# A selective-scan kernel: the product with C moves to GpSimd, and the decay factors are stored as fp16

### What does this kernel compute?

```python
delta = softplus(xp[..., -1:] * w_dt + b_dt)
dA  = exp(delta[..., None] * A)                      # [b, l, 2048, 16]
dBx = (delta * xc)[..., None] * B_in[:, :, None, :]
def step(h, inp):
    dA_t, dBx_t, C_t = inp
    h = dA_t * h + dBx_t
    y_t = jnp.einsum('bdn,bn->bd', h, C_t)
    return (h, y_t)
y = ys + D_param * xc
y = y * silu(z)
out = y @ W_out.T
```

### What was edited?

dA is stored as fp16 instead of float32. `hc` becomes two buffers, used by tiles in turn. The product of `hc` with `crep` is taken out of VectorE's program and put into GpSimd's: VectorE marks `hcr` after its copy out of `hc`, then waits for `yc` and goes on with the adds. GpSimd does the products of tiles 0 to 6 between its two halves of vv (behind the transfers of the layer-norm output and of the next x), and those of tiles 7 to 15 behind the second half. Only behind tile 15 does its program reach the next iteration's wait for `xpev`, the bounce of `bcsb`, and `brep`, `crep` and `dtrep`.

```diff
-    dA = [tsb(f"dA{j}", [P, 8 * T], F32) for j in range(3)]
+    dA = [tsb(f"dA{j}", [P, 8 * T], FP16) for j in range(3)]
-    hc = tsb("hc", [P, NST * T], BF16)
+    hc2 = [tsb(f"hc{j}", [P, NST * T], BF16) for j in range(2)]
...
+                def emit_yc(dt):
+                    jd = i * NDT + dt
+                    ev.wait(g, f"hcr_{jd}")
+                    if jd >= 2:
+                        ev.wait(g, f"ydt_{(jd - 2) // NDT}_{(jd - 2) % NDT}")
+                    j = g.tensor_tensor(hc2[dt % 2][:], hc2[dt % 2][:],
+                                        crep[par][:], OP.mult)
+                    j = g.drain()
+                    ev.inc(j, "gc", 1)
+                    ev.mark(f"yc_{jd}", "gc")
+
                 vhalf(0)
                 if i > 0:
                     emit_y1st(g, i - 1)
                 if i + 1 < n_iters:
                     emit_xcast(g, i + 1)
+                for dt in range(0, 7):
+                    emit_yc(dt)
                 vhalf(1)
+                for dt in range(7, NDT):
+                    emit_yc(dt)
...
                     jx = v.tensor_copy(
                         scar[:, dt * NST:(dt + 1) * NST],
-                        hc[:].rearrange("p (n t) -> p n t", n=NST)[:, :, T - 1])
+                        hcb[:].rearrange("p (n t) -> p n t", n=NST)[:, :, T - 1])
+                    jx = ev.inc(jx, "vc", 1)
+                    ev.mark(f"hcr_{jd}", "vc")
                     v.drain()
-                    jx = v.tensor_tensor(hc[:], hc[:], crep[par][:], OP.mult)
+                    ev.wait(v, f"yc_{jd}")
+                    jx = v.tensor_add(hcb[:, 0:8 * T], hcb[:, 0:8 * T], hcb[:, 8 * T:16 * T])
                     v.drain()
```

More of the change, by code:

```diff
@@ L763, in _ @@
                         ev.wait(v, f"zsil_{i}_{dt // 8 * 8 + 7}")
-                    jh0 = (i * NDT + dt) * 2
+                    jd = i * NDT + dt
+                    hcb = hc2[dt % 2]
+                    jh0 = jd * 2
                     for nh in range(2):
@@ L789, in _ @@
                         v.drain()
-                        jx = v.tensor_tensor_scan(hc[:, nh * 8 * T:(nh + 1) * 8 * T],
+                        jx = v.tensor_tensor_scan(hcb[:, nh * 8 * T:(nh + 1) * 8 * T],
                                                   dA[jh % 3][:], dbx[0][:],
@@ L797, in _ @@
                         scar[:, dt * NST:(dt + 1) * NST],
-                        hc[:].rearrange("p (n t) -> p n t", n=NST)[:, :, T - 1])
+                        hcb[:].rearrange("p (n t) -> p n t", n=NST)[:, :, T - 1])
+                    jx = ev.inc(jx, "vc", 1)
+                    ev.mark(f"hcr_{jd}", "vc")
                     v.drain()
-                    jx = v.tensor_tensor(hc[:], hc[:], crep[par][:], OP.mult)
+                    ev.wait(v, f"yc_{jd}")
+                    jx = v.tensor_add(hcb[:, 0:8 * T], hcb[:, 0:8 * T], hcb[:, 8 * T:16 * T])
                     v.drain()
-                    jx = v.tensor_add(hc[:, 0:8 * T], hc[:, 0:8 * T], hc[:, 8 * T:16 * T])
+                    jx = v.tensor_add(hcb[:, 0:4 * T], hcb[:, 0:4 * T], hcb[:, 4 * T:8 * T])
                     v.drain()
-                    jx = v.tensor_add(hc[:, 0:4 * T], hc[:, 0:4 * T], hc[:, 4 * T:8 * T])
+                    jx = v.tensor_add(hcb[:, 0:2 * T], hcb[:, 0:2 * T], hcb[:, 2 * T:4 * T])
                     v.drain()
-                    jx = v.tensor_add(hc[:, 0:2 * T], hc[:, 0:2 * T], hc[:, 2 * T:4 * T])
-                    v.drain()
-                    jx = v.tensor_add(hc[:, 0:T], hc[:, 0:T], hc[:, T:2 * T])
+                    jx = v.tensor_add(hcb[:, 0:T], hcb[:, 0:T], hcb[:, T:2 * T])
                     v.drain()
                     jx = v.scalar_tensor_tensor(gtmp[:], xc[par][:, dt * T:(dt + 1) * T],
-                                                dp_sb[:, dt:dt + 1], hc[:, 0:T],
+                                                dp_sb[:, dt:dt + 1], hcb[:, 0:T],
                                                 OP.mult, OP.add)
```

### Where does the old version spend its time?

How to read it: one execution, slowest core, us unless ns; L and a number is a source line. 1 busy time by engine, 2 the same in 40 slices (tenths; PEclk the granted TensorE clock), 3 DMA queues, 4 the chain that set the end, 5 groups by cost and what they waited for, 6 DMA issues and landing times.

```text
span 8062.9 us, 68304 instructions; the slowest of 8 cores (8001.7 to 8062.9 us)
## 1 busy us (share of the span) xinstructions
PE 3676.4 (46%) x18720; PEld 1902.3 (24%) x18720; DVE 4838.7 (60%) x4777; ACT 3235.5 (40%) x8279; POOL 360.4 (4%) x514
## 2 busy tenths in 40 slices
PE   4445353342523425234262342524420277768887
PEld 2213232130321303123031230312310122222222
DVE  1000488888888888888888888888889200000000
ACT  4443354444544445454443544445443122212222
POOL 0010000000000000000000000000000100000000
PEclk9999576675766757666576665756655588888888
DMA  3576242231413214132241322413210333343333
GB/s 83 113 127 143 68 134 68 79 97 45 137 66 82 89 53 125 67 93 89 53 127 62 95 86 57 120 58 102 88 52 13 62 99 100 94 105 99 98 92 93
DMA packets 591441, 708.02 MB, mean 88 GB/s; under 512 B 421359, under 2 KB 421359, under 8 KB 552160
## 3 DMA queue, kind: packets, MB, share of 16 engines
q1 hardware_dynamic: 561024, 608.48, 25.0%
q0 software_dynamic: 30048, 95.17, 6.7%
HBM read 707.33 MB, written 71.84 MB: 97 GB/s over the span
## 4 chain that ended last, share of the span: by engine, by line
DVE 42%; PE 20%; DMA 10%; ACT 10%; issue 5%; DVEq 2%; another core or an unknown queue 1%; ACTq 1%; POOL 0%; POOLq 0%; SPq 0%
DVE hc L790 21%; PE ps_xz L586 6%; PE ps_h L977 6%; DVE dbx L768 6%; DVE hc L800 5%; DMA w_r<-w2T_scr 5%; DMA w1s_r<-win1s_scr 4%; ACT dA L710 4%; PE ps_oB L1009 3%; DVE hc L802 3%; DVE hc L804 2%; DVE gtmp L810 1%; DVE ybuf L814 1%; DVE hc L806 1%; PE ps_h L980 1%
## 5 line engine op out<-in xcount | busy, mean ns | idle before, releaser
L710 ACT ACTIVATE dA<-delta,a_sb 128x256 f32<-128x256 f32 x4096 | 1681.8, 494 | 1671.2 <-DVE hc L790 1663.7
L790 DVE TENSOR_TENSOR_SCAN hc<-dA,dbx 128x2048 bf16<-128x2048 f32 x512 | 2267.6, 4429 | 39.5 <-issue 2.4
L586 PE MATMUL ps_xz<-xT,w1s_r 128*128 128x256 bf16 x8192 | 1066.6, 294 | 407.9 <-ACT xc L663 242.3
L768 DVE TENSOR_TENSOR dbx<-vv,brep 128x2048 bf16<-128x2048 bf16 x512 | 631.8, 1234 | 924.9 <-POOLq L543 780.4
L586 PEld LDWEIGHTS ps_xz<-xT,w1s_r 128*128 128x128 bf16 x8192 | 840.0, 105 | 606.2 <-issue 436.8
L379 PE MATMUL ps_wo<-wout_r,ybuf 128*128 128x512 bf16 x1024 | 415.9, 560 | 1172.7 <-DVE ybuf L814 880.5
L571 PE MATMUL ps_tr<-ident,x_bf 128*128 128x128 bf16 x256 | 68.0, 266 | 1494.0 <-ACT xT L648 1143.0
L602 PE MATMUL ps_xz<-xT,win_r 128*128 128x256 bf16 x2048 | 405.9, 375 | 457.8 <-ACT zsil L671 262.0
L800 DVE TENSOR_TENSOR hc<-hc,crep 128x4096 bf16<-128x4096 bf16 x256 | 586.9, 2292 | 20.2 <-issue 1.3
L1009 PE MATMUL ps_oB<-w_r,h_sb 128*128 128x512 bf16 x2048 | 506.5, 391 | 120.1 <-DMA w_r<-w2T_scr 106.3
L977 PE MATMUL ps_h<-y1T,w1t_sb 128*128 128x512 bf16 x2048 | 491.1, 383 | 11.9 <-DVE su_sb L1095 11.1
(11 more groups left out here) (114 smaller groups left out, 3816.8 us busy)
## 6 DMA issues: line engine op xcount, KB each, us to landing
w1s_r<-win1s_scr SPq DMA_DIRECT2D x256, 1024.0 KB, 5.1
w_r<-w2T_scr SPq DMA_DIRECT2D x512, 256.0 KB, 3.3
win_r<-winT_scr SPq DMA_DIRECT2D x256, 256.0 KB, 3.0
wout_r<-woutT_scr SPq DMA_DIRECT2D x256, 256.0 KB, 3.4
win1s_scr<-p_stage SPq DMA_DIRECT2D x64, 256.0 KB, 2.3
brep<-bc_scr POOLq DMA_DIRECT2D x16, 1024.0 KB, 8.4
crep<-bc_scr POOLq DMA_DIRECT2D x16, 1024.0 KB, 13.2
out<-outsb SPq DMA_DIRECT2D x32, 512.0 KB, 3.8
```

The source lines that it names most:

```text
L586: jx = t.matmul(pst[:], w1s_ring[jj % 2][:, (k4 * NKD + kt) * P:(k4 * NKD + kt + 1) * P], xT[par][:, kt * TE + 1 + k4:kt * TE + 1 + k4 + T ...
L710: jx = s.activation(da_t[:, n8 * T:(n8 + 1) * T], delta[dt % 8][:], AF.Exp, scale=a_sb[:, dt * NST + n:dt * NST + n + 1])
L768: jx = v.tensor_tensor(dbx[0][:].rearrange("p (n t) -> p n t", n=8), vv[par][:, dt * T:(dt + 1) * T].unsqueeze(1) .broadcast_to([P, 8, T]) ...
L790: jx = v.tensor_tensor_scan(hc[:, nh * 8 * T:(nh + 1) * 8 * T], dA[jh % 3][:], dbx[0][:], 0.0, OP.mult, OP.add)
```

### What were the times without the change?

| | |
|---|---|
| time, median of 2 runs | 8105.5 us (8099.4 to 8111.7) |
| the profiled execution's own time | 8065.7 us |
| its span (slowest core) | 8062.9 us |
| VectorE / ScalarE / TensorE / GpSimd busy | 4838.7 / 3235.5 / 3676.4 / 360.4 us |
| VectorE's share of the chain that ended last | 42%, the scan alone (L790) 21%, the product with C (L800) 5% |
| VectorE's first and last dbx (L768) start at | 910.2 and 6281.6 us |
| scan, 512 of 128x2048 | 2267.6 us busy, 4429 ns each |
| product with C, 256 of 128x4096 | 586.9 us busy, 2292 ns each |
| crep, issue to landing | 13.2 us median |

### Did it help?

The kernel now needs 21.1% more time.

The changed kernel takes 9785.4 us (median of 11 runs, 9757.8 to 9835.9) against 8090.7 us for the kernel before (10 runs): ratio 1.211, 95% interval 1.207 to 1.215. It is 1695 us slower, inside the predicted range of 9750 to 10500 us and 315 us under the predicted 10100 us.

A forecast was written before the change was run, and what follows sets the result against it. VectorE was taken to bound the Mamba stage, with GpSimd's product wholly on its path. 8105 + 1740 (6.8 us x 256 tiles) + 250 (iteration ends) = 10095 us; predicted 10100 us, range 9750 to 10500.

The forecast's parts named there:

- product off VectorE: Mamba stage, each tile: the product with C leaves VectorE, saving 2.29 us and about 0.1 us of gap.
- fp16: dA's type in the Mamba stage: brings nothing in the sum; the scan stays at 4.43 us.
- GpSimd's time would lie wholly on the path: Each tile: VectorE waits where the product stood, starting nothing of the next tile despite two `hc` buffers.
- The size of the product: GpSimd's product per tile, 4096 elements at 2.0 to 2.5 ns: 8.3 to 10.1 us, taken as 8.9.
- The handoff: Between VectorE and GpSimd in each tile: 0.3 us for two handoffs.
- The later end of an iteration: Iteration's end: bounce waits behind tile 15's product, delaying layer norm statistics; 17 us in each of 15 iterations, 250 us.
- the strongest case against the forecast: Scan and GpSimd product: fp16 halves the scan, bf16 product about 4.5 us, total 7840 us; faster by over 2%: 0.02.
- the starting time: Time of the kernel before, to which the forecast added its costs: 8105 us.

### Why was the prediction right?

The sum was: product off VectorE, 2.4 us per tile won; GpSimd's product in its place, 8.9 us, and 0.3 us of handoff; a later end of each iteration, 17 us in 15 iterations; fp16, nothing; 10095 us in all. Measured were 9785.4 us, 1.211 times the 8090.7 us of the kernel before (1.207 to 1.215).

**Main cause.** VectorE sets the Mamba stage's time, and the change replaces 2.29 us of its work per tile by 7.92 us of GpSimd's work in which VectorE does nothing. A tile goes from 19.45 to 25.32 us; 256 x 5.87 = 1503 us of the 1695. With the multiplication put back on VectorE, and the new order and handshakes kept, the kernel took 8449.8 us, so that about 1335 us hang on the multiplication.

**That GpSimd's time would lie wholly on the path: right.** VectorE idles 8.27 us in a typical tile, 7.92 us of it GpSimd's product. The reason given, that VectorE waits in place and starts nothing of the next tile, is what the program does, but it is not the whole of it. With the adds moved one tile back, so that VectorE had two scans to do meanwhile, the kernel still took 9538.6 us: a VectorE add of 0.69 us took 8.24 us under the product, and ended 0.54 us after it. With the product cut into 16 pieces as well it took 9173.5 us, still 1.136 times the time before. In these runs VectorE's and GpSimd's operations with two inputs in SBUF hardly ran at the same time, so a better order won back only 247 us of the 1695, and 612 us with short pieces. The Trainium skill names the conflict in "GPSIMD Engine Reference", section 8: GpSimd shares its SBUF interfaces with VectorE and contends with VectorE instructions that have two SBUF inputs. The trace agrees, with 7.7 us of 24.75 lost per tile when the adds were moved; how large the contention is that page does not say.

**The size of the product: too high.** It was scaled from the one product that GpSimd made already, vv = delta * xc, 0.63 us for 256 columns, to 8.3 to 10.1 us for a tile's 4096 columns, and taken as 8.9. (With the 0.1 us of fixed cost that it assumed, 5.06 us for eight make 2.08 ns per column, not 2.0, and a lower bound of about 8.6 us.) It measured 7.92 us for 4096 columns, 1.93 ns per column. The fixed cost of an instruction was set too low: the same bf16 product in pieces of 256 columns took 0.63 us each while VectorE was idle (ten in 6.29 us), just what vv takes, so vv's one float32 operand is not the reason. Sixteen such pieces are 10.1 us against 7.92 in one, which leaves about 0.14 us per instruction (an estimate from these two numbers); taken off vv, it gives 8.0 us. This is the term that was mis-sized: 1.0 us x 256 = 250 us of the 315 us by which the forecast was high. The handoff, taken as 0.3 us, measured 0.28 us where nothing was multiplied, and 0.35 us in the changed kernel (8.27 - 7.92).

**The later end of an iteration: right in mechanism, near in size.** The forecast had the bounce (the copy of B, C and dt to DRAM, from where they are read back), the landing of that reading and half of a delta in a row ahead of the layer norm's statistics. The wait for the statistics grew from 7.05 to 27.39 us, 20.3 us where 17 were estimated. With the bounce and the loads moved ahead of tile 15's product the wait was 7.05 us again and the kernel took 9478.1 us, 307 us less, against 15 x 20.3 = 305 us worked out. The list of what stands ahead of the statistics lacked tile 0's dA, 6.5 us on ScalarE, and how 17 us came from it is not said, so the nearness is partly luck. The wait was taken as 14 us before the change; 14.1 us was the sum over two iterations of the window, 7.05 us each.

**What was left out.** The slower tiles give other work time to finish. VectorE's idle time before dbx, the product that feeds the scan, fell from 924.9 to 762.4 us: at tile 8 the kernel before had waited 7.5 us for the second half of vv, and 63.4 us in all for dA, of which 1.0 us stayed. Some of it came back as a longer wait at tile 7, 13.03 us instead of 8.27, since vv stands ahead of that product in GpSimd's program: 72 us in all. VectorE's last adds of an iteration no longer collide with vv either (1.20 us for an add of 0.69 us before). From one store of the layer norm's output to the next an iteration grew by 105.9 us (medians, 444.9 against 339.0), where 16 x 5.87 + 20.3 are 114.2. Over the whole kernel 1503 + 305 - 1695 = 113 us come back, a gain that the forecast did not have. The 315 us by which the forecast was high are thus 238 us too much for the tiles (6.8 against 5.87 us each), these 113, 14 of the starting time (8105 against 8091) and 5 of rounding, less 55 us too little for the ends of iterations (250 against 305).

**fp16: right.** Alone it measured a ratio of 1.002 (0.998 to 1.007). The scan took 4426 ns with fp16 and 4429 with float32, the exponential 494 ns with both. So the strongest case against the forecast, a scan at half the time and a product at 4.5 us, had nothing in it.

### What carries over to other kernels?

Before work is moved from the bounding engine to an idle one, ask for what the bounding engine can do meanwhile, and look in the trace for places where the two already run together. Here VectorE's adds beside vv were the warning. In the kernel before, the same add in one tile, and in a later tile where GpSimd's vv starts at 2219.75 us:

```profile
2200.31 0.69 DVE L804 TENSOR_TENSOR hc<-hc 128x1024 bf16<-128x1024 bf16 x1
...
2219.76 1.20 DVE L804 TENSOR_TENSOR hc<-hc 128x1024 bf16<-128x1024 bf16 x1
```

Two operations with two SBUF inputs each, on VectorE and GpSimd, are best counted as if they ran one after the other. Moving a product that takes 3.5 times as long there (7.92 against 2.29 us) then loses, as it did in each order tried here. And an instruction with a wait, put into a queue that also issues transfers, delays everything behind it: move the transfer ahead of it, which gave back 307 us here. The moved adds, the short pieces and the early bounce were not run together; the differences measured would make it 9173.5 - 307, about 8870 us (an estimate), still slower than the kernel before.

### What did the runs show of the hardware that was not expected?

- Under one long GpSimd product a VectorE instruction with two SBUF inputs stands until the product is over, even one of eight columns (0.17 us of work recorded as 7.72 us). The profile counts that as VectorE's busy time: with the same instructions, busy rose from 4228.6 us in the changed kernel to 6183.6 us with the adds one tile later. A small operation with a huge spread of durations is the sign of it.
- It goes both ways: GpSimd's product took 8.95 us instead of 7.92 when it was issued under a running add of 1.23 us, and a piece of 256 columns took 4.78 us instead of 0.63 under a scan.
- With the product in short pieces the engines take turns, and most VectorE instructions pay about 0.3 us whatever their length, the scan of 4.42 us as well as an operation of 0.17 us; GpSimd's 16 pieces took 22.23 us per tile.
- Cutting a GpSimd product costs about 0.14 us per piece even while VectorE is idle (16 x 0.63 against 7.92 us, an estimate); a float32 operand in place of a bf16 one made no difference to a product of 256 columns (8 in 5.06 us against 10 in 6.29 us).
- ScalarE's exponentials were untouched in all of this, 494 ns each.
